# Feature transposes of the first attention moved from TensorE to transfers, its weight casts spread anew, and one gate sum moved up

### Which function is being tuned?

```python
# x: (8, 2048, 1024) float32, one batch row to a core
x = x + 0.5 * ffn(layernorm(x))       # gated: down(silu(gate(x)) * up(x)), int weights / 127
x = x + attn(layernorm(x))            # linear attention, below
x = x + 0.5 * ffn(layernorm(x))       # the same weights again

# attn
q, k, v = heads(x @ Wq) * s, heads(x @ Wk) * s, heads(x @ Wv)    # 16 heads of 64
z = q @ omega.T - 0.5 * sum(q * q)                   # 128 features a head, for q and for k
phi = exp(z - max(z)) / sqrt(128) + 1e-6
out_t = phi(q_t) @ S_t / (phi(q_t) @ s_t + 1e-6)     # S, s: running sums over the past of
                                                     # phi(k) v and of phi(k)
h = gamma * (x + out @ Wo - mean) / sqrt(var + 1e6) + beta
attn = relu(h @ W1 + b1) @ W2 + b2
```

### Which lines change?

`FX_BLOCK = 0` sends block 0 down the path of blocks 1 to 3: 32 transfers that transpose features, a depth of four items in place of three, projections that alternate between two banks, and no `pe_ftr` or `act_fme` there. Under that attention GpSimd issues 20 pieces of the cast at listed steps in place of 24; two follow while the queries of block 1 are projected and two during its values. In `quads(2)` the sum of the half before the last is issued ahead of the products of the quad before, and the eviction of the last output projection waits for the last sum at its third tile only.

```diff
--- before.py
+++ after.py
@@ -44,7 +44,7 @@
 )
 P_B21_B11, P_B11, P_B22, P_B12_B22, P_B11_B12, P_B11_B22, P_B21_B22 = range(7)
 
-FX_BLOCK = 1
+FX_BLOCK = 0
 IT_BLOCK = 1
 
 
@@ -693,7 +693,6 @@
                 return
             if j == 0:
                 e.wait_ge(s_exp, 32 * (b + 1))
-                e.wait_ge(s_fme, 32 * min(b + 1, FX_BLOCK))
                 e.wait_ge(s_am, 32 * (b + 1))
                 e.wait_ge(s_sacc, 32 * (b + 1))
                 e.wait_ge(s_scl, 32 * (b + 1))
@@ -834,7 +833,8 @@
         def sp_ftr(e, t):
             o = (t % 3) * 512
             e.wait_ge(s_feat, t + 1)
-            e.wait_ge(s_o, t - 3)
+            if t >= 4:
+                e.wait_ge(s_o, t - 3)
             e.dma_start(ffm[:, (t % 4) * 512:(t % 4 + 1) * 512]
                         .rearrange("p (k t) -> p k t", k=4),
                         ftm[:, o:o + 512], transpose=True).then_inc(s_fxb[t % 4], 16)
@@ -993,18 +993,19 @@
             e.tensor_tensor(xt(4 * b + j), xt(4 * b + j), b2r[:, :],
                             op=ALU.add).then_inc(s_b2x, 1)
 
-        CAST_AT = (4, 10, 16, 22)
+        CAST_AT = ((2, 5, 8, 10, 13, 16, 21, 26, 32, 37, 40, 42, 45, 48, 50, 53, 56, 58, 61, 64),
+                   (4, 10, 16, 22))
 
         def pool_attn(e, b):
             for s in range(NSTEP):
                 i = s // 2
                 if s % 2 == 0 and 0 <= i - 5 < 32 and (b < 3 or i - 5 < 24):
                     pool_state(e, 32 * b + i - 5)
-                if b == 0 and s < 66 and (s + 1) * 28 // NSTEP != s * 28 // NSTEP:
+                if b == 0 and s in CAST_AT[0]:
 
                     e.wait_ge(s_pk, 32 * b + min(i + 1, 32))
                     cast_piece(e)
-                if b == 1 and s in CAST_AT:
+                if b == 1 and s in CAST_AT[1]:
                     e.wait_ge(s_pk, 32 * b + i + 1)
                     cast_piece(e)
                 if b > 0 and s in (8, 16, 24, 32):
@@ -1290,7 +1291,7 @@
                     wait_stored(e, 4)
                     wait_stored(e, 5)
                     e.wait_ge(s_sp2, 32)
-                for hh in halves(ps):
+                def add(hh):
                     t, c = t_buf(ps, hh), c_buf3(ps, hh)
                     e.wait_ge(s_tc, 4 * hh + 4)
                     n_free = 2 * ((hh - HALF0[ps]) // 2 - (hh + 1) % 2)
@@ -1298,8 +1299,16 @@
                         e.wait_ge(s_hq, HALF0[ps] + n_free)
                     e.tensor_tensor(one(c, 1, 2).rearrange("p (a c) -> p a c", a=2),
                                     two(t, 0, 2), two(t, 1, 2), op=ALU.add).then_inc(s_cc, 1)
+
+                last = halves(ps)[-1]
+                for hh in halves(ps):
+                    if ps == 3 or hh != last - 1:
+                        add(hh)
+                    if ps == 2 and hh == last - 2:
+                        add(last - 1)
                     if hh % 2:
                         q = FIRST_QUAD[ps] + (hh - HALF0[ps]) // 2
+                        c = c_buf3(ps, hh)
                         e.wait_ge(s_si, hh // 2 + 1)
                         e.wait_ge(s_te, 4 * hh + 4)
                         e.wait_ge(s_cc, hh + 1)
@@ -1314,12 +1323,19 @@
                 if b == 3:
                     quads(2)
                 if b == 0:
+                    for i in range(2):
+                        e.wait_ge(s_qk, 17 + 3 * i)
+                        cast_piece(e)
                     e.wait_ge(s_xr0, 64)
                     for i in range(3):
                         e.wait_ge(s_wo, 4 + 6 * i)
                         cast_piece(e)
                 for j in range(4):
                     pool_rstd(e, sti_no(b) + j, 1e6)
+                if b == 0:
+                    for i in range(2):
+                        e.wait_ge(s_v, 20 + 8 * i)
+                        cast_piece(e)
             for j in range(4):
                 pool_ln_rstd(e, LN3, 2, j)
             e.wait_ge(s_xr3, 64)
@@ -1904,7 +1920,9 @@
                         if b == 0:
                             e.wait_ge(s_xr0, 64)
                         if b == 3:
-                            e.wait_ge(s_cc, half_no(2, LAST_QUAD, 0))
+                            e.wait_ge(s_cc, half_no(2, LAST_QUAD, 0) - 1)
+                    if b == 3 and hf == 0 and t == 2:
+                        e.wait_ge(s_cc, half_no(2, LAST_QUAD, 0))
                     n = st_no(LN2, b) + t
                     e.wait_ge(s_rstd, n + 1)
                     e.wait_ge(s_wo, 16 * b + hf * 8 + 4 + t + 1)
```

### Where does the old version spend its time?

The page is one execution under the profiler, slowest core; times in us unless marked ns, Lnnn a source line. Parts: engine busy times, 40 slices in busy tenths (PEclk is TensorE's granted clock), DMA queues, the critical chain, the costliest instruction groups (busy, mean ns, idle before and its releaser), DMA issues.

```text
span 1726.0 us, 30244 instructions; the slowest of 8 cores (1718.7 to 1726.0 us)
## 1 busy us (share of the span) xinstructions
PE 1695.1 (98%) x8909; PEld 816.0 (47%) x9088; DVE 944.0 (55%) x1852; ACT 506.0 (29%) x1062; POOL 352.4 (20%) x421
## 2 busy tenths in 40 slices
PE   8999999999999999999999999999999999999999
PEld 5444444445544445544555445544444444444444
DVE  4222434247689446754476447744675823356765
ACT  3122101334431136422552156311350132035500
POOL 3011200001111012201020112100392002049910
PEclk9999999999999999999999999999999999999999
DMA  8999998978879779997679679999864799666545
GB/s 178 225 227 207 197 222 220 167 186 147 157 131 218 225 174 186 205 201 178 158 174 193 175 167 188 192 244 271 223 155 144 178 278 316 204 166 153 157 138 169
DMA packets 215851, 331.94 MB, mean 192 GB/s; under 512 B 123280, under 2 KB 144656, under 8 KB 215696
## 3 DMA queue, kind: packets, MB, share of 16 engines
q1 hardware_dynamic: 202880, 283.79, 63.0%
q0 software_dynamic: 12816, 46.21, 19.0%
HBM read 297.75 MB, written 74.19 MB: 215 GB/s over the span
## 4 chain that ended last, share of the span: by engine, by line
PE 92%; DMA 3%; DVE 2%; issue 2%; SPq 0%; POOL 0%; ACT 0%; DVEq 0%; POOLq 0%; ACTq 0%
PE d_ps L1358 25%; PE d_ps L1414 18%; PE d_ps L1391 17%; PE d_ps L1491 12%; PE d_ps L1595 5%; PE d_ps L1458 5%; PE a_ps L1458 4%; PE a_ps L868 1%; PE a_ps L770 1%; PE a_ps L771 1%; DMA ring<-gu_i 1%; DMA ring<-w_b 1%; PE a_ps L822 1%; DMA gs<-th_t 0%; PE a_ps L894 0%
## 5 line engine op out<-in xcount | busy, mean ns | idle before, releaser
L1414 PE MATMUL d_ps<-ring,big 128*128 128x512 bf16 x995 | 232.0, 379 | 1.8
L1358 PE MATMUL d_ps<-fmX,ring 128*128 128x512 bf16 x912 | 212.6, 379 | 2.7 <-DMA ring<-gu_i 1.1
L791 ACT ACTIVATE att<-a_ps,nmax 128x128 bf16<-128x128 f32 x512 | 146.5, 369 | 233.3 <-DVE nmax L778 191.9
L1391 PE MATMUL d_ps<-fmZ,ring 128*128 128x512 bf16 x744 | 176.8, 379 | 1.5 <-issue 0.2
L1358 PE MATMUL d_ps<-fmZ,ring 128*128 128x512 bf16 x664 | 153.2, 379 | 0.4
L1414 PEld LDWEIGHTS d_ps<-ring,big 128*128 128x128 bf16 x1024 | 95.1, 98 | 99.3 <-issue 0.4
L1391 PE MATMUL d_ps<-fmX,ring 128*128 128x512 bf16 x626 | 139.6, 379 | 1.0 <-DMA ring<-w_b 0.3
L1358 PEld LDWEIGHTS d_ps<-fmX,ring 128*128 128x128 bf16 x944 | 90.8, 98 | 104.9 <-issue 1.2
L1664 ACT ACTIVATE th_t<-d_ps 128x512 f32<-128x512 f32 x83 | 49.6, 597 | 275.0 <-PE d_ps L1358 268.5
L1883 DVE SCALAR_TENSOR_TENSOR x_tm<-d_ps,x_tm 128x512 f32<-128x512 f32 x144 | 93.2, 683 | 50.7 <-PE d_ps L1491 50.7
L857 POOL CAST sb<-Sf 128x130 bf16<-128x130 f32 x120 | 38.4, 320 | 399.2 <-PE a_ps L899 377.3
(11 more groups left out here) (228 smaller groups left out, 2471.8 us busy)
## 6 DMA issues: line engine op xcount, KB each, us to landing
ring<-w_b SPq DMA_DIRECT2D x128, 512.0 KB, 5.5
ring<-gu_b SPq DMA_DIRECT2D x64, 512.0 KB, 7.7
ring<-d_c SPq DMA_DIRECT2D x63, 512.0 KB, 5.2
w_b<-w_f POOLq DMA_DIRECT2D x32, 512.0 KB, 9.2
ring<-gu_i POOLq DMA_DIRECT2D x24, 512.0 KB, 12.1
gu_b<-ring SPq DMA_DIRECT2D x24, 512.0 KB, 26.5
ring<-q_b SPq DMA_DIRECT2D x16, 512.0 KB, 5.2
ring<-k_b SPq DMA_DIRECT2D x16, 512.0 KB, 5.5
```

Source lines behind the costliest of these rows:

```text
L791: r = e.activation(ftm[:, o + j * 128:o + (j + 1) * 128], p_of(t)[:, j * 128:(j + 1) * 128], AF.Exp, bias=nmax[:, (t % 2) * 4 + j:(t % 2) ...
L1358: r = e.matmul(d_ps[bank][:, :], ring[:, so + g * 1024 + k * 128:so + g * 1024 + (k + 1) * 128], xT[:, k * 512:(k + 1) * 512], start=(k == ...
L1391: r = e.matmul(d_ps[bank][:, :], ring[:, so + j * 1024 + k * 128: so + j * 1024 + (k + 1) * 128], xT[:, k * 512:(k + 1) * 512], start=(k = ...
L1414: r = e.matmul(d_ps[t][:, :], lhs[:, o:o + 128], ring[:, so + i * 512:so + (i + 1) * 512], start=(s == 0 and i == 0), stop=(s == n_slots - ...
```

### How fast was the old version?

| | |
|---|---|
| median of 3 runs | 1726.87 us |
| profiled execution | 1727.53 us, span 1726.0 us on the slowest core |
| PE busy | 1695.1 us, 98% |
| DVE busy | 944.0 us, 55% |
| ACT busy | 506.0 us, 29% |
| POOL busy | 352.4 us, 20% |
| DMA | mean 192 GB/s |

### What was predicted before the run?

The prediction took TensorE, busy 98% of the span, to bound the kernel. Its terms, -13.5 + 2 + 2.3 + 0.5 = -8.7 us, led from 1726.9 to 1718 us, range 1711 to 1725.

### Faster or slower?

Slower: a run takes 0.8% more time than it did.

The changed kernel took 1739.38 us (median of 4 runs, 1737.29 to 1741.24) where the kernel before took 1725.78 us: ratio 1.008, 95% interval 1.0068 to 1.0093. So it is slower by 13.6 us, 0.7 to 0.9%.

The account below looks back on a forecast made before the run.

Parts of the forecast that it names:

- the 32 transfers take queue time: First attention: transfers of transposed features take queue time, with fewer casts there and a depth of four; 0.5 us given back.
- The forecast's other side: First attention: transfers land late behind casts and ring loads, TensorE waits some 0.5 us per item, 16 us; about 1734 us.
- A sum for one core: Whole kernel: savings and losses on TensorE's list added as -13.5 + 2 + 2.3 + 0.5 = -8.7 us.
- The size of the gain on TensorE: First attention: 32 items each lose four transposes, 0.46 or 0.40 us per item; 13 to 14.5 us, taken as 13.5.
- VectorE's limit: Down projection under the attention's last third: full VectorE can't follow; about nine items, 3.8 us of transposes, 2 us given back.
- The moved sum: Ahead of the last output projection: a 2.35 us sum before GpSimd's products moves TensorE's wait by about 2.3 us.

### Why was the prediction wrong?

The forecast was 1718 us, a range of 1711 to 1725 us; the kernel took 1739.4 us, 0.8% above the kernel before. It said where TensorE would save and lose, and summed it for one core.

**Main cause: casts issued by GpSimd delay two kinds of transfers that TensorE depends on, and the change put them in each other's way.** With the casts under and behind the first attention left out, the changed kernel took 1720.3 us, and its twin with TensorE's transposes 1726.1 us; with all casts in, the two took 1739.4 and 1733.2 us. So the casts turn a gain of 5.8 us from the transfers into a loss of 6.1 us. The same casts cost nothing in the kernel before, 1725.9 us beside the twin's 1726.1 us. Without casts a transposing transfer of the first attention lands in 2.3 us (median, 4.9 at most on any core); with them on the slowest core it was 6.7 us and 17.7 at most, and TensorE waits up to 3.2 us at one place, with the clock at its lower level behind it. Two parts, each shown alone:

- *The moved pieces.* Two of them start 1.1 and 6.3 us behind the reload of block 0's x rows. It lands after 21.4 us on the slowest core where 12.2 us were taken on that core before, and TensorE stands 2.5 to 4.9 us ahead of the rest of the output projection on seven of eight cores. With TensorE's transposes restored the kernel still took 1733.2 us, 6.3 us above the kernel before in the runs beside it. With just those two pieces put some 30 us later, the wait was gone on all cores, and the time was 1733.9 us and no lower, since the second attention's transposes were then late behind casts, with a wait of up to 7.5 us.
- *The transposing transfers.* With the casts where they were before, they gave 1736.2 us, 9.3 us above the kernel before: waits of 1 to 6.4 us on six of eight cores, at places that differ from core to core.

Of this the forecast said: "the 32 transfers take queue time, but the casts there are fewer and the depth is four steps; I give 0.5 us". That is the step that failed most: what the casts cost the change is 19.1 us on the slowest core (1739.4 against 1720.3 us), in place of 0.5. The casts moved behind the attention were not followed to where they went. Before, the reload took up to 13.3 us. By the changed kernel's traces TensorE stands once it takes more than some 17 us, an estimate (a wait of 4.3 us at 21.4 us to landing on one core, of 2.5 us at 19.5 us on another), so two pieces beside it were enough. The forecast's other side (late behind casts, 16 us lost, about 1734 us) named the right mechanism for the transposes, but as 0.5 us in each of 32 items; the traces show a few waits of up to 6.4 us, on other items on each core, and it did not name the reload.

*A sum for one core was the second failure.* The metric is the slowest of eight. The fastest core did gain, 1714.2 us against 1718.8 us on average, 4.6 us, where the kernels without casts are 5.8 us apart. Averaged over the cores the four runs are at 1724.9 us against 1721.8 us for 17 runs of the kernel before. The rest of the 13.6 us is spread: 22.9 us between fastest and slowest core, 6.5 us before.

*The size of the gain on TensorE was doubled.* The forecast took 13.5 us, from 97 ns for each of the 128 transposes by their busy time, and 0.46 us for the four of an item by the chain. In the timeline of the kernel before, the four and what follows them are:

```profile
490.11 0.39 PE L808 MATMUL a_ps<-ident,att 128*128 128x128 bf16 x4
490.33 0.19 PE L894 MATMUL a_ps<-qkv,att 128*128 128x65 bf16 x1
490.36 0.20 PE L899 MATMUL a_ps<-sb,att 128*128 128x65 bf16 x1
490.39 0.19 PE L894 MATMUL a_ps<-qkv,att 128*128 128x65 bf16 x1
490.42 0.19 PE L899 MATMUL a_ps<-sb,att 128*128 128x65 bf16 x1
490.45 0.23 PE L822 MATMUL a_ps<-qkv,att 128*128 128x65 bf16 x2
490.73 0.59 PE L1358 MATMUL d_ps<-fmX,ring 128*128 128x512 bf16 x2
```

The next matmul starts 0.22 us after the first of the four: 55 ns each, 7.0 us for all 128, since the ends of pipelined matmuls overlap what follows. The 0.46 us held six other small matmuls that stay. The Trainium skill, "TensorE: Matmul & The Clock Gate", section "Back-to-back issue gap", gives N / 2.4 + 2.5 ns for an isolated gap at the full clock, an estimate of 56 ns for 128 columns; the trace agrees with 55. The same section puts a real stream of weight load and matmul pairs at about 81 ns for 128 columns, and the four here, each with its weight load, are not that slow. Measured on core 0, where no transfer was late in it: 6.7 us in the stretch of gate and up tiles, where 104 of the 128 transposes stood (5.7 us at 55 ns; 0.4 us more was a wait that is gone).

*VectorE's limit was right in kind.* Under the down projection, where VectorE was the busier engine, nothing was saved, 79.5 us as before. The forecast put nine items there and gave back 2 us of their 3.8 us; the other 24 transposes, six items, stood there, 1.3 us at the right size, and all of it is given back.

*The moved sum was mis-sized, with no effect on the outcome.* The forecast added 2.3 us, the length of the sum, since it now stands ahead of the products that VectorE's subtraction waits for. The sum does stand there, but VectorE's subtraction fell from 3.28 to 1.22 us. Before, it started 0.16 us behind another sum on GpSimd and ended 1.1 us after that sum did; after, it started 0.04 us ahead of a sum and did not wait. TensorE's wait became 2.4 us on all cores, from 2.9 to 3.2 us on four and 1.0 us on four. Alone the moved sum gave a ratio of 1.000 (0.9989 to 1.001).

### What carries over to other kernels?

Before work is moved from an engine to transfers, list the transfers with the least slack and what else runs on the queues beside them; a bulk transfer that nobody waits for soon, such as a cast of later weights, still sets when the small urgent ones land. When such bulk is moved, look at what it will stand beside in its new place. On several cores, judge by the slowest: late landings that differ from core to core take away a gain that every undisturbed core shows. And take a small matmul's price from start to next start, not from its busy time.

### What did the runs show of the hardware?

- A transfer in flight from GpSimd slows those of SyncE a great deal, and the rate of bytes does not show it: from 480 to 500 us on core 1 of the changed kernel only 2.52 MB moved, 126 GB/s, below the kernel's mean of 192 GB/s before, while packets of the two queues took 76.2% and 50.4% of the 16 engines' time. Queue, packets, MB, share of the 16 engines:

```profile
q1 hardware_dynamic: 2305, 1.47, 76.2%
q0 software_dynamic: 284, 1.04, 50.4%
```

  The Trainium skill, "DMA: Bandwidth & Descriptors", section "Issuing engines are not separate DMA queues", says that transfers started by different engines end up on the same 16 DMA engines and interleave; the runs agree, with 2.3 us to landing without casts and 6.7 us with them. The landing grows with the number of pieces beside it: medians of 2.3 us with none, 5.3 to 7.6 us over the eight cores with 20 pieces, and 7.3 to 10.3 us with 24.
- SyncE's sequencer itself is held in such a stretch, so that what stands behind is late too: one transposing issue took up to 5.5 us on that core, and 1.2 us as a median. Why the issue takes that long is not shown.

```profile
481.30 10.06 SPq L838 DMA_TRANSPOSE att<-att  x2
```

- The same wait can leave the clock as it is or not. All eight cores of the changed kernel stood 2.4 us ahead of the last output projection; on cores 1, 2 and 5 the granted clock was then 0.50 for about 3 us, on the other five 1.00, and the next 60 matmuls took 14.7 to 14.8 us in place of 13.1 us.
- A subtraction on VectorE and a sum or product on GpSimd, both of 128 x 1024 values, did not run at the same time in these rows: the one that started second took about its own time after the other had ended. VectorE's took 1.22 us when it started 0.04 us ahead of GpSimd's, which then took 3.39 us; it took 3.28 us when it started 0.16 us behind one of 2.35 us, and 1.99 us when it started 1.45 us behind one of 2.36 us.
